# Experts on sorted token slots in DRAM, and split loads of the tower's weights

## The chip, the cores and the metric

The kernel runs on one core of one Trainium2 chip. The metric is the device time of one execution in microseconds (us). The kernel before was timed three times: 4841.60, 4844.56 and 4848.49 us, median 4844.56 us.

## The reference, cut to what matters

The input is 2 sequences of 1024 tokens, 256 numbers to a token. The first layer is an embedding, a latent attention and a tower of six local-attention layers. The second layer is a gated linear attention and a mixture of experts. The last part is the one that the change rewrites:

```python
xn = layernorm(h3)                              # per token, no gain
scores = sigmoid(xn @ gate_w.T)                 # 16 experts
top4 of scores + gate_b                         # which experts a token takes
weights = 2.5 * scores[top4] / sum(scores[top4])
expert(x) = (silu(g) * u) @ w2.T  with  g, u = split(x @ w13.T)   # 256 -> 128, 128 -> 256
out = h3 + sum over the 4 chosen experts of weight * expert(xn) + shared_expert(xn)
```

The 16 routed experts and the one shared expert have the same size. All arithmetic is float32.

## The kernel before, in words

A tile is 128 tokens (the partitions) by 256 numbers. There are 8 tiles in each of the 2 sequences, 16 in all. The program is a row of stages, each with its own tensors and with a barrier of the five engines behind it. Inside a stage every engine follows its own list of instructions, and an engine waits where the code says `wait_ge` on a semaphore. All plain DMAs are issued by SyncE (SP) on one queue in the order of its code.

The tower (`local_tower`) runs 96 units (6 layers, 8 tiles, 2 sequences) in a software pipeline: in each slot TensorE handles five units at different ages. At the last tile of a layer SP loads the next layer's weights into the same buffers. `load_wff` (L998 to L1014) issues seven DMAs on one semaphore, `wff_in`: w1, b1, b2, the two norm vectors, and w2 in two parts. It is called in `slot` (L1092) after the unit's last contraction (`contracted`). The first unit of the new layer waits for all seven in `keep_yT` (L1416), `expand`, `keep_gate` and `keep_x1`. `move_values` and `keep_values`, which shift the windowed values by DMA, stand ahead of it on SP.

The linear attention (`gla_stage`) loads its 13 constants and then, as `later`, the experts' weights w13 (4352 KB) and w2 (2176 KB) on the same queue. Behind them on SP stand the inputs of its second token tile, issued inside its loop when `h2_ready` of the first tile is up (L1829). VectorE adds them in `norms` (L2092).

`moe_route` (L2222 on) works in four rounds of four tiles. VectorE takes the statistics of a tile, GpSimd the reciprocal root, TensorE turns the normalised tile and multiplies it by the gate weights, ScalarE applies the sigmoid, and VectorE picks the four largest of 16 with `max` and `match_replace` and normalises the weights into `comb_all`, which is zero for an expert that is not chosen.

`moe_experts` (L2404 on) runs every token tile through all 17 experts, two experts to a step, one tile of each sequence to an iteration, eight iterations. In a step TensorE multiplies the turned tile by w13 of two experts (`gate_up`, L2502), turns the hidden tiles of an earlier step (`turn`, L2512), and adds the result of w2 to one bank for the whole tile (`down`, L2521). ScalarE does silu (L2545) and copies the turned hidden tile (L2552), VectorE multiplies by the other half and by the token's weight (`weigh`, L2573) and adds the residual at the end of a tile (L2581). A dynamic address is used here for the row of the tile only, from a loop counter.

An indirect DMA, in which each of 128 partitions names its row in DRAM, is used once in this kernel: the embedding's 16 gathers, issued by GpSimd (L272).

Of the kernel before, what the change touches and what calls it, by code (L numbers as in the profile page):

```python
# [24 lines left out]
P = 128  # L25
# [798 lines left out]
def local_tower(nc, ident_dram, trig_dram, band_dram, shift_dram, h_dram, scale_dram, wqkv_dram, wo_dram,  # L824
# [30 lines left out]
    with ExitStack() as ctx:  # L855
# [66 lines left out]
        wqkv_in, wo_in, wff_in = sem("wqkv_in"), sem("wo_in"), sem("wff_in")  # L922
# [56 lines left out]
        def _(sp):  # L979
# [18 lines left out]
            def load_wff(l):  # L998
                w2_l = w2_dram[bass.ds(l, 1), :, :]
# [6 lines left out]
                with nc.allow_non_contiguous_dma(reason="256 gains and biases, one to a partition"):  # L1006
                    sp.dma_start(lng[:, :], lng_dram[bass.ds(l, 1), :].rearrange("l (c p) -> p (l c)", p=P))\
                        .then_inc(wff_in, 16)
                    sp.dma_start(lnb[:, :], lnb_dram[bass.ds(l, 1), :].rearrange("l (c p) -> p (l c)", p=P))\
                        .then_inc(wff_in, 16)  # L1010
                sp.dma_start(w2[:, 0:FC - 1, :], w2_l[:, 0:(FC - 1) * P, :].rearrange("l (c p) n -> p (l c) n", p=P))\
                    .then_inc(wff_in, 16)
                sp.dma_start(w2[0:FTAIL, FC - 1, :], w2_l[:, (FC - 1) * P:F, :].rearrange("l p n -> p (l n)"))\
                    .then_inc(wff_in, 16)  # L1014
# [58 lines left out]
            def slot(end, mid, seen, front, ahead, new_layer=None):  # L1073
# [33 lines left out]
            load_keep(0)  # L1107
            sp.wait_ge(consts_set, 1)
            load_wff(0)
# [35 lines left out]
        def _(pe):  # L1145
# [134 lines left out]
            def expand(u, b, g):  # L1280
                k = 2 * u + b
                if g == 0:
                    pe.wait_ge(s["yT_begun"], nth("yT_begun", k))
                    pe.wait_ge(wff_in, 16 * 7 * ((u >> TILE_BITS) + 1))
# [71 lines left out]
        def _(act):  # L1356
# [58 lines left out]
            def keep_yT(u, b):  # L1415
                act.wait_ge(wff_in, 16 * 7 * ((u >> TILE_BITS) + 1))  # L1416
# [47 lines left out]
        def _(dve):  # L1464
# [91 lines left out]
            def keep_gate(u, b, j):  # L1556
                k = 2 * u + b
                if j == 0:
                    dve.wait_ge(wff_in, 16 * 7 * ((u >> TILE_BITS) + 1))
# [64 lines left out]
        def _(pool):  # L1624
# [33 lines left out]
            def keep_x1(u, b):  # L1658
# [5 lines left out]
                pool.wait_ge(wff_in, 16 * 7 * ((u >> TILE_BITS) + 1))  # L1664
# [557 lines left out]
def moe_route(nc, ident_dram, h3_dram, gate_w_dram, gate_b_dram, h3_all, xT_all, comb_all):  # L2222
# [3 lines left out]
    LANES = 4  # L2226
    ITERS = NB * T // P // LANES
    EXPERTS = gate_w_dram.shape[1]
# [3 lines left out]
    ROUTE_SCALE = 2.5  # L2232

    with ExitStack() as ctx:
        ctx.enter_context(nc.cleanup_on_exit())
        def sb(name, shape, dt=F32):
            return ctx.enter_context(nc.sbuf_tensor("mr_" + name, shape, dt))

        def sem(name):
            return nc.alloc_semaphore("mr_" + name)  # L2240

        def each(name, shape):
            return [sb(f"{name}{b}", shape) for b in range(LANES)]

        ident = sb("ident", [P, P])
        gate_w = sb("gate_w", [P, KC, EXPERTS])
        gate_b = sb("gate_b", [P, EXPERTS])
        minus_half = sb("minus_half", [P, 1])
        stats, mv, ve, rstd = each("stats", [P, 6]), each("mv", [P, 2]), each("ve", [P, 1]), each("rstd", [P, 1])
        xn, xT = each("xn", [P, D]), each("xT", [P, KC, P])  # L2250
        scores, biased = each("scores", [P, EXPERTS]), each("biased", [P, SLOTS])
        best, chosen = each("best", [P, WIDE]), each("chosen", [P, WIDE])
        marked, taken, total = each("marked", [P, SLOTS]), each("taken", [P, EXPERTS]), each("total", [P, 1])
        t_bank = [ctx.enter_context(nc.psum_tensor(f"mr_t{b}", [P, 512], F32)) for b in range(LANES)]
        g_bank = [ctx.enter_context(nc.psum_tensor(f"mr_g{b}", [P, 512], F32)) for b in range(LANES)]
        const_in, h3_in, filled = sem("const_in"), sem("h3_in"), sem("filled")
        NAMES = ["stats_ready", "mv_ready", "ve_ready", "rstd_ready", "xn_ready", "t_full", "xT_ready", "xT_kept",
                 "g_full", "scores_ready", "biased_ready", "best_ready", "chosen_ready", "marked_ready", "taken_ready",
                 "weights_ready", "total_ready", "inverse_ready", "comb_ready"]
        s = [{n: sem(f"{n}{b}") for n in NAMES} for b in range(LANES)]  # L2260
        act_gate, dve_gate, pool_gate = sem("act_gate"), sem("dve_gate"), sem("pool_gate")

        def now(i):

            return i + 2

        def rows(b, i):
            return bass.ds(b * ITERS + i, 1)

        block = ctx.enter_context(nc.Block())  # L2270

        @block.sync
        def _(sp):
            for b in range(LANES):
                for n in NAMES:
                    sp.sem_inc(s[b][n], 1)
            sp.dma_start(h3_all[:, :, :], h3_dram.rearrange("b (i p) d -> p (b i) d", p=P)).then_inc(h3_in, 16)
            for dst, src in ((ident[:, :], ident_dram), (gate_w[:, :, :], gate_w_dram.rearrange("(c p) n -> p c n", p=P)),
                             (gate_b[:, :], gate_b_dram.partition_broadcast(P))):
# [419 lines left out]
```

## Time and profile before

| | |
|---|---|
| median of three runs | 4844.56 us |
| the profiled execution: time | 4848.85 us |
| the profiled execution: span, first to last instruction | 4847.1 us |
| TensorE busy | 4427.5 us, 91% of the span |
| VectorE, ScalarE, GpSimd busy | 65%, 55%, 39% |
| mean granted TensorE clock | 0.960 of 2.4 GHz |
| tower | about 780 to 3840 us |
| linear attention | 3840 to 4385 us |
| routing and experts | 4385 to 4847 us |

The span is one execution taken by the profiler. Busy shares are averages over stages with different limits, so each stage is read alone. Lines are written L1147; tensors carry a prefix for the stage (lt the tower, ga the linear attention, mr the routing, me the experts).

### The profile page before, as it was taken

How to read it: one execution, taken by the hardware profiler on the slowest of the kernel's cores; microseconds unless marked ns; L12 is line 12 of the kernel's file. 1: busy time of each engine (PE TensorE's matmuls, PEld its weight loads, DVE VectorE, ACT ScalarE, POOL GpSimd, SP SyncE). 2: the span in 40 equal slices, each digit the busy share in tenths (PEclk: the TensorE clock that was granted, in tenths of full speed). 3: DMA queues.
4: the chain of work that ended last, by engine and by line, in shares of the span. 5: the costliest groups of instructions: out<-in, count | busy, mean ns of one | idle time of the engine just before them, and what ended most of it. 6: DMA issues, size and time to landing. Idle time of an engine off the chain costs nothing. (4 is left out here: it accounts for less than half of the span.)

```text
span 4847.1 us, 95079 instructions
## 1 busy us (share of the span) xinstructions
PE 4427.5 (91%) x29952; PEld 2913.7 (60%) x29952; DVE 3154.7 (65%) x5591; ACT 2648.4 (55%) x7286; POOL 1908.3 (39%) x1604
## 2 busy tenths in 40 slices
PE   4689994999999999999999999999999688885999
PEld 2443333666666666666666666666666466663666
DVE  4465544777777777777777777777777466664222
ACT  1224442777767776777677767776777333332222
POOL 1001113555545555555455555554555133331000
PEclk9799997999999999999999999999999899996999
DMA  0000003111121112111211121112111200000000
GB/s 18 0 2 1 1 1 139 34 34 34 32 86 34 34 34 92 34 32 31 86 34 34 34 92 34 34 32 60 34 34 32 103 16 13 13 9 21 5 5 6
DMA packets 142249, 169.91 MB, mean 35 GB/s; under 512 B 34215, under 2 KB 123930, under 8 KB 140252
## 3 DMA queue, kind: packets, MB, share of 16 engines
q1 hardware_dynamic: 141404, 168.44, 12.2%
q8 instruction: 38, 0.62, 0.1%
q0 software_dynamic: 768, 0.53, 0.0%
q14 instruction: 39, 0.32, 0.0%
HBM read 99.01 MB, written 20.99 MB: 25 GB/s over the span
## 5 line engine op out<-in xcount | busy, mean ns | idle before, releaser
L1147 PE MATMUL lt_a<-lt_wqkv,lt_xsT 128*128 (+1 forms) x2304 | 1106.6, 603 | 2.6 <-ACT lt_xsT L1360 2.6
L1650 POOL TENSOR_TENSOR lt_turn_s<-lt_raw,lt_rot_s 128x512 f32<-128x512 f32 x384 | 662.1, 1745 | 1050.4 <-DVE lt_ss L1490 1050.4
L1398 ACT ACTIVATE lt_sm<-lt_sm,lt_minus_max 128x128 f32<-128x128 f32 x1536 | 594.1, 396 | 1.1
L1147 PEld LDWEIGHTS lt_a<-lt_wqkv,lt_xsT 128*128 128x128 f32 x2304 | 401.5, 191 | 312.5 <-issue 297.3
L1655 POOL TENSOR_TENSOR lt_rn<-lt_ss,lt_minus_half 128x16 f32<-128x16 f32 x192 | 560.4, 2919 | 0.0
L1147 PE MATMUL lt_o<-lt_w,lt_yT 128*128 128x341 f32 x1536 | 481.5, 457 | 16.0 <-ACT lt_yT L1419 16.0
L1368 ACT ACTIVATE lt_raw<-lt_a 128x512 f32<-128x512 f32 x384 | 228.3, 595 | 445.8 <-PE lt_a L1147 443.0
L1488 DVE TENSOR_REDUCE lt_ss<-lt_turn_s 128x16 f32<-128x1024 f32 x192 | 233.2, 1215 | 310.1 <-issue 168.3
L1147 PEld LDWEIGHTS lt_o<-lt_w,lt_yT 128*128 128x128 f32 x1536 | 287.8, 193 | 179.0 <-issue 48.5
L1147 PE MATMUL lt_o<-lt_wo,lt_oT 128*128 128x256 f32 x1536 | 347.2, 379 | 0.0
L1498 DVE TENSOR_TENSOR lt_turn_c<-lt_raw,lt_rot_c 128x1024 f32<-128x1024 f32 x192 | 335.2, 1746 | 0.0
L1147 PEld LDWEIGHTS lt_o<-lt_wo,lt_oT 128*128 128x128 f32 x1536 | 291.8, 190 | 39.6
L1506 DVE TENSOR_TENSOR lt_turn_c<-lt_turn_c,lt_turn_s 128x1024 f32<-128x1024 f32 x192 | 234.9, 1223 | 120.3 <-POOL lt_turn_s L1650 120.2
L634 ACT ACTIVATE ma_pT<-ma_t 128x512 f32<-128x512 f32 (+3 forms) x384 | 167.7, 488 | 252.4 <-PE ma_t L547 142.5
L1398 ACT ACTIVATION_READ_ACCUMULATOR lt_sm<-lt_sm,lt_minus_max 128x1 f32 x1536 | 299.6, 195 | 0.0
L1472 DVE TENSOR_TENSOR lt_sm<-lt_s,lt_band 128x512 f32<-128x512 f32 x384 | 246.5, 683 | 69.0 <-PE lt_s L1147 53.2
L1514 DVE TENSOR_TENSOR lt_turn_c<-lt_turn_c,lt_rn 128x1024 f32<-128x1024 f32 x192 | 258.3, 1365 | 17.2 <-POOL lt_rn L1655 8.6
L1147 PE MATMUL lt_s<-lt_w,lt_fT 128*128 128x256 f32 x1152 | 264.7, 379 | 0.6 <-ACT lt_fT L1430 0.6
L2502 PE MATMUL me_bank_g<-w,me_xT 128*128 128x512 f32 (+1 forms) x576 | 255.9, 571 | 9.4 <-DMA me_ident<-in_ident 9.4
L2573 DVE SCALAR_TENSOR_TENSOR me_hidden<-me_bank_g,me_comb,me_silu 128x128 f32<-128x128 f32 x272 | 83.6, 346 | 274.7 <-ACT me_silu L2545 274.7
L1480 DVE TENSOR_REDUCE lt_minus_max<-lt_sm 128x4 f32<-128x512 f32 x384 | 243.4, 675 | 0.0
L1407 ACT ACTIVATE lt_pT<-lt_p 128x512 f32<-128x512 f32 x384 | 206.6, 589 | 62.1 <-PE lt_p L1231 62.1
(265 smaller groups left out, 8695.1 us busy)
## 6 DMA issues: line engine op xcount, KB each, us to landing
lt_v_back<-lt_v SPq DMA_DIRECT2D x192, 256.0 KB, 2.9
lt_wqkv<-in_ffn_wqkv SPq DMA_DIRECT2D x6, 3072.0 KB, 14.8
lt_xs<-tower_rows SPq DMA_DIRECT2D x192, 64.0 KB, 1.8
lt_x<-tower_rows SPq DMA_DIRECT2D x96, 128.0 KB, 2.0
tower_rows<-lt_out_tile SPq DMA_DIRECT2D x96, 128.0 KB, 1.7
lt_w<-in_ffn_w SPq DMA_DIRECT2D x6, 1364.0 KB
lt_trig<-in_trig SPq DMA_DIRECT2D x48, 128.0 KB, 2.1
lt_wo<-in_ffn_wo SPq DMA_DIRECT2D x6, 1024.0 KB, 5.6
```

Of the source, the lines that this page charges most:

```text
L1147: return nc.tensor.matmul(out, lhsT, rhs, start=start, stop=stop)
L1368: nc.scalar.activation(raw[b][:, half, heads, :].rearrange("p h d -> p (h d)"), a_bank[j][:, :], ACT.Copy)
L1398: last = nc.scalar.activation(tile, tile, ACT.Exp, bias=minus_max[b][:, r, e, i:i + 1], accum_out=total[:, r, e, i:i + 1])
L1472: nc.vector.tensor_tensor(sm[b][:, r, e, :, :], s_bank[e][:, :].rearrange("p (i n) -> p i n", n=SEEN), band[:, :].unsqueeze(1).to_broadcas ...
L1480: nc.vector.reduce_max(minus_max[b][:, r, e, :], sm[b][:, r, e, :, :], AX, negate=True)\
L1488: nc.vector.reduce_sum(ss[:, half, :], turn_s[:, half, :, :], AX).then_inc(s["squares_summed"], 1)
L1498: nc.vector.tensor_tensor(turn_c[:, half, :, :], raw[b][:, half, :, :], rot_c[:, half, :].unsqueeze(1).to_broadcast([P, HEADS, HD]), ALU.m ...
L1506: nc.vector.tensor_tensor(turn_c[:, half, :, :], turn_c[:, half, :, :], turn_s[:, half, :, :], ALU.add)\
L1514: nc.vector.tensor_tensor(both, both, rn[:, half, :].unsqueeze(2).to_broadcast([P, HEADS, HD]), ALU.mult)\
L1650: last = nc.gpsimd.tensor_tensor(turn_s[:, half, :, first:first + H2], raw[b][:, half, :, other:other + H2], rot_s[:, half, first:first + ...
L1655: nc.gpsimd.tensor_tensor(rn[:, half, :], ss[:, half, :], minus_half[:, :], ALU.pow)\
L2502: last = nc.tensor.matmul(g_bank[r][:, 0:cols], xT[b][:, c, :], w13[:, c, experts(p).start:experts(p).stop, :].rearrange("p e n -> p (e n) ...
```

## The change

**Experts.** One function replaces `moe_route` and `moe_experts`. The two sequences are two groups. Routing takes a group's 8 tiles at once. Then each group gets a table of 6144 rows (48 tiles of 128) in DRAM, sorted by expert, with each expert's rows rounded up to whole tiles. A token's slot is the count of tokens ahead of it with the same expert (TensorE, by a triangular matrix of ones) plus the expert's first slot. GpSimd scatters each normalised token tile to its four slots by 4 indirect DMAs, 32 to a group. Then 48 tiles to a group run through one expert each, whose number TensorE reads from a tensor in SBUF into a register; 8 tiles to a group run through the shared expert. Results go to a second table in DRAM, and GpSimd gathers them back, 4 indirect DMAs to a token tile, after all 48 stores of the group have landed. VectorE adds them with the weights. The code is written out, not looped. The rows of the first table are cleared beforehand: 12 DMAs of 1 MB, from a DRAM tensor of zeros, are appended to `later` in `gla_stage`.

**Tower.** `load_wff` keeps five DMAs and is called as soon as the unit's last `hidden_kept` and `x1_kept` are up, ahead of `move_values` and `keep_values`; w2's two DMAs become `load_w2` on a semaphore of its own, `w2_in`, at the old place. `contract` waits for `w2_in`; the other waits go from 7 to 5 DMAs.

```diff
             def slot(end, mid, seen, front, ahead, new_layer=None):
...
+                if new_layer is not None:
+                    sp.wait_ge(s["x1_kept"], nth("x1_kept", 2 * u + b))
+                    sp.wait_ge(s["hidden_kept"], nth("hidden_kept", 2 * u + b, 3))
+                    load_wff(new_layer)
                 M(move_values)
                 V(keep_values)
                 if new_layer is not None:
                     sp.wait_ge(s["contracted"], nth("contracted", 2 * u + b))
-                    sp.wait_ge(s["x1_kept"], nth("x1_kept", 2 * u + b))
-                    load_wff(new_layer)
+                    load_w2(new_layer)
...
             def contract(u, b, scores_ahead):
                 k = 2 * u + b
+                pe.wait_ge(w2_in, 16 * 2 * ((u >> TILE_BITS) + 1))
...
             def keep_yT(u, b):
-                act.wait_ge(wff_in, 16 * 7 * ((u >> TILE_BITS) + 1))
+                act.wait_ge(wff_in, 16 * 5 * ((u >> TILE_BITS) + 1))
...
-def moe_route(nc, ident_dram, h3_dram, gate_w_dram, gate_b_dram, h3_all, xT_all, comb_all):
-def moe_experts(nc, ident_dram, w13, w2, h3_all, xT_all, comb_all, out_dram):
...
+    PER = T * TOP // P + EXPERTS
+    RT = GROUPS * PER
+    LOADS, STORES, GATHERS = 4, 4, 4
+    ITEMS = [("shared", i) for i in range(TILES)] + [("routed", k) for k in range(RT)] + \
+            [("shared", TILES + i) for i in range(TILES)]
+    MIX_AT = {TILES + PER + 5 * i + 10: i for i in range(TILES)}
...
+            def load(k):
+                if k % PER == 0:
+                    sp.wait_ge(scattered[k // PER], 16 * TILES * TOP)
+                if k >= LOADS:
+                    sp.wait_ge(x_turned, k - LOADS + 1)
+                sp.dma_start(xg[k % LOADS][:, :], x_rows[k // PER][(k % PER) * P:(k % PER + 1) * P, :]).then_inc(loaded[k % LOADS], 16)
+            def store(k):
+                sp.wait_ge(y_drained, ITEMS.index(("routed", k)) + 1)
+                sp.dma_start(y_rows[k // PER][(k % PER) * P:(k % PER + 1) * P, :], ys[k % STORES][:, :]).then_inc(stored[k % STORES], 16)
...
+            for g in range(GROUPS):
+                pool.wait_ge(s["slots_ready"], g + 1)
+                for i in range(TILES):
+                    for j in range(TOP):
+                        pool.indirect_dma_start(
+                            out=x_rows[g],
+                            out_offset=bass.IndirectOffsetOnAxis(
+                                ap=slot_of[g][:, i, j:j + 1].bitcast(mybir.dt.uint32), axis=0),
...
+            for i in range(GROUPS * TILES):
+                g, r = i // TILES, i % GATHERS
+                if i % TILES == 0:
+                    for q in range(STORES):
+                        pool.wait_ge(stored[q], 16 * (g + 1) * PER // STORES)
+                if i >= GATHERS:
+                    pool.wait_ge(mixed, TOP * (i - GATHERS + 1))
+                for j in range(TOP):
+                    pool.indirect_dma_start(
+                        out=got[r][:, j, :], out_offset=None, in_=y_rows[g],
...
+            def gate_up(n):
+                kind, k = ITEMS[n]
+                if n >= 2:
+                    pe.wait_ge(hidden_ready, n - 1)
+                if kind == "routed":
...
+                    experts[n] = nc.values_load(expert[g][0:1, k % PER:k % PER + 1], engines=[mybir.EngineType.PE],
...
+                    pe.wait_ge(x_kept, k + 1)
+                    x = [xgT[k % 2][:, c, :] for c in range(KC)]
+                    w = [w13[:, c, bass.ds(experts[n], 1), :].rearrange("p e n -> p (e n)") for c in range(KC)]
...
+            for n in range(-2, N + 1):
+                if n + 2 < N:
+                    turn_x(n + 2)
+                if 0 <= n + 1 < N:
+                    gate_up(n + 1)
+                if 0 <= n < N:
+                    turn_h(n)
+                if n >= 1:
+                    down(n - 1)
...
+            for n in range(-1, N + 1):
+                if 0 <= n < N:
+                    keep_h(n)
+                if n + 1 < N:
+                    gated(n + 1)
+                if n >= 1:
+                    keep_y(n - 1)
+                if n in MIX_AT:
+                    mix(MIX_AT[n])
+            for i in range(TILES, GROUPS * TILES):
+                mix(i)
...
         gla_stage(nc, *gla_inputs, h3_dram,
+                  [(w13[:, :, :, :], w13_dram.rearrange("(c p) e n -> p c e n", p=P)), (w2[:, :, :], w2_dram)] +
+                  [(x[n, :, :], zeros) for x in cleared for n in range(x.shape[0])])
```

Of an item, `turn_x` turns its 128x256 rows (2 transposes), `gate_up` multiplies by its expert's w13, `turn_h` turns the hidden tile, `down` multiplies by w2. ScalarE copies the turned rows (`keep_x`) and does silu (`gates`); VectorE copies the turned hidden tile (`keep_h`), multiplies (`gated`) and copies the result (`keep_y`). `mix` is four dependent VectorE operations of 128x256 on a gathered tile; the eight of the first group stand among the items of the second, one after every fifth item.

## Rows read from the trace of the kernel before

**Rows 1.** Busy time by stretch: routing, then experts; count behind x, clock, DMA share.
```profile
4384.60:4460.80 76.20, 21.81 (x96) 18.76 (x96) 33.91 (x235) 20.02 (x41) 16.14 (x36) 0.53 0.10 32
4460.80:4847.10 386.30, 382.67 (x1392) 236.29 (x1392) 89.63 (x288) 100.50 (x295) 7.63 (x28) 0.99 0.02 5
```

**Rows 2.** The chain of waits that ended last: its shares of the span, by line.
```profile
by line: PE me_bank_g L2502 4.9%; PE me_bank_y L2521 2.4%; PE me_bank_t L2512 0.6%; DMA me_ident<-in_ident 0.0%; issue 0.0%; DVE me_y L2581 0.0%; SPq L2467 0.0%; SPq L2464 0.0%; DVEq L2581 0.0%; SPq L2460 0.0%; SPq L2461 0.0%; SPq L2468 0.0
```

**Rows 3.** Timeline of TensorE in the experts: start us, us, operation, count.
```profile
4470.47 1.88 PE L2502 MATMUL me_bank_g<-w,me_xT 128*128 128x512 f32 x4
4472.19 0.38 PE L2512 MATMUL me_bank_t<-me_ident,me_hidden 128*128 128x128 f32 x2
4472.41 1.03 PE L2521 MATMUL me_bank_y<-w,me_hT 128*128 128x256 f32 x4
4473.27 1.88 PE L2502 MATMUL me_bank_g<-w,me_xT 128*128 128x512 f32 x4
```

**Rows 4.** PE's sequencer on a register operation (ns min/median/max), and the matmuls beside it.
```profile
L1164 PEldq FUSED_REGOPS  x46: 51/51/57, 865.2 to 3674.2; - x46
...
864.11 3.62 PE L1147 MATMUL lt_o<-lt_wo,lt_oT 128*128 128x256 f32 x16
```

**Rows 5.** The tile `lt_keep`, 0.5 KB from DRAM: us to landing.
```profile
DMA to landing us min/median/max: 1.5/1.6/14.9
```

**Rows 6.** Indirect DMAs on GpSimd, second and last of 16, and their landing.
```profile
24.54 1.00 POOL L272 DMA_INDIRECT emb_rows<-in_embedding,mp_rows  x1 [0.30 <-issue]
...
42.78 1.00 POOL L272 DMA_INDIRECT emb_rows<-in_embedding,mp_rows  x1 [0.30 <-issue]
...
emb_rows<-in_embedding,mp_rows POOLq DMA_INDIRECT x16, 2.5
```

**Rows 7.** Timeline of the routing stage: its first instruction, statistics, gate matmuls, `max`.
```profile
4387.78 0.06 DVE L2284 MEMSET mr_minus_half<- 128x1 f32 x1 [3.36 <-PEq L1721]
...
4401.37 1.41 DVE L2295 BATCH_NORM_STATS2 mr_stats<-h_all 128x6 f32 x4 [12.74 <-DMA mr_gate_b<-in_gate_b]
...
4406.59 3.43 PE L2385 MATMUL mr_g<-mr_gate_w,mr_xT 128*128 128x16 f32 x16
...
4410.44 0.71 DVE L2321 MAX8 mr_best<-mr_biased 128x8 f32<-128x24 f32 x4
```

**Rows 8.** Groups by line and shape: VectorE and ScalarE in the experts; busy us, mean ns.
```profile
L2573 DVE SCALAR_TENSOR_TENSOR me_hidden<-me_bank_g,me_comb,me_silu 128x128 f32<-128x128 f32 x272 | 83.6, 346 | 274.7 <-ACT me_silu L2545 274.7
...
L2581 DVE TENSOR_TENSOR me_y<-me_bank_y,h_all 128x256 f32<-128x256 f32 x16 | 6.7, 419 | 23.8 <-PE me_bank_y L2521 23.8
...
L2545 ACT ACTIVATE me_silu<-me_bank_g 128x128 f32<-128x128 f32 x16 | 4.4, 278 | 20.8 <-PE me_bank_g L2502 20.8
```

**Rows 9.** A 128 KB store of the experts' stage: issues, KB each, us to landing.
```profile
out<-me_y SPq DMA_DIRECT2D x16, 128.0 KB, 1.7
```

**Rows 10.** Linear attention: landing of 128 KB loads at L1801, the second tile's load, its use.
```profile
DMA to landing us min/median/max: 2.0/2.1/15.8
...
3866.70 0.35 SPq L1801 DMA_DIRECT2D ga_h<-h_rows  x1
...
3924.45 0.74 DVE L2092 TENSOR_TENSOR ga_h<-ga_h,ga_tower 128x256 f32<-128x256 f32 x2
```

**Rows 11.** Ten microseconds of the linear attention's loads, columns as in rows 1; last number GB/s.
```profile
3860.00:3870.00 10.00, 0.66 (x2) 0.29 (x2) 2.75 (x10) 0.07 (x1) 1.84 (x4) 0.50 1.05 415
```

**Rows 12.** Waits in the whole run: PE at the tower's expansion, ACT for the weights; us, times.
```profile
PE lt_o L1147 <- ACT lt_yT L1419: 16.0, 8, 3.0
...
  ACT lt_yT L1419: 24.5, 5
```

**Rows 13.** TensorE's clock in the first attention stage, two neighbouring stretches.
```profile
120.00:125.00 5.00, 1.84 (x13) 1.15 (x11) 4.08 (x13) 2.00 (x5) 1.07 (x2) 1.00 0.00 0
125.00:130.00 5.00, 3.21 (x14) 2.71 (x14) 1.60 (x3) 0.59 (x1) 0.00 (x0) 0.53 0.00 0
```

**Rows 14.** One GpSimd operation of the tower, ns min/median/max.
```profile
L1650 POOL TENSOR_TENSOR lt_turn_s<-lt_raw,lt_rot_s x384: 1252/1294/2253, 808.4 to 3764.0; 128x512 f32<-128x512 f32 x192
```

More of the change, by code:

```diff
@@ L2404, in moe_experts @@
[L2404 to L2418 removed]
+    GROUPS = NB
@@ L2445, in moe_experts @@
[L2445 to L2453 removed]
+        order = sb("order", [P, 2, P])
@@ new lines, in moe_stage @@
+        weights, total = group("weights", [TILES, EXPERTS]), group("total", [TILES])
+        comb = group("comb", [TILES, EXPERTS])
+        ahead = group("ahead", [TILES + 1, EXPERTS])
+        over, tiles_of = group("over", [EXPERTS, TILES]), group("tiles_of", [EXPERTS])
+        part, base = group("part", [EXPERTS, EXPERTS]), group("base", [EXPERTS])
+        until = group("until", [EXPERTS])
+        place = group("place", [TILES, EXPERTS])
+        own = group("own", [TILES, WIDE])
+        slot_of = group("slot_of", [TILES, TOP], mybir.dt.int32)
@@ new lines, in moe_stage @@
+        same, weight = group("same", [TILES, TOP, EXPERTS]), group("weight", [TILES, TOP])
+        below = [sb(f"below{g}", [1, PER, EXPERTS]) for g in range(GROUPS)]
+        expert_f = [sb(f"expert_f{g}", [1, PER]) for g in range(GROUPS)]
+        expert = [sb(f"expert{g}", [1, PER], mybir.dt.int32) for g in range(GROUPS)]
+        xg = [sb(f"xg{r}", [P, D]) for r in range(LOADS)]
+        xgT = [sb(f"xgT{r}", [P, KC, P]) for r in range(2)]
+        silu = [sb(f"silu{r}", [P, INTER]) for r in range(2)]
@@ L2526, in _, with mm @@
-            pe.wait_ge(const_in, 16)
-            with pe.Fori(0, TILES) as i:
-                for n in range(len(STEPS) + 3):
-                    if n < len(STEPS):
-                        gate_up(i, n)
-                    if 0 <= n - 2 < len(STEPS):
-                        turn(i, n - 2)
-                    if 0 <= n - 3:
-                        down(i, n - 3)
+            def mm(out, lhsT, rhs, start=True, stop=True):
+                return nc.tensor.matmul(out, lhsT, rhs, start=start, stop=stop)
@@ new lines, in turn_h, with down @@
+            def turn_h(n):
+                pe.wait_ge(hidden_ready, n + 1)
+                if n >= 2:
+                    pe.wait_ge(h_kept, n - 1)
+                nc.tensor.transpose(t_bank[n % 2][:, 0:P], hidden[n % 2][:, :], ident[:, :]).then_inc(h_turned, 1)
+            def down(n):
+                kind, k = ITEMS[n]
+                pe.wait_ge(h_kept, n + 1)
+                if n >= 2:
+                    pe.wait_ge(y_drained, n - 1)
+                w = w2[:, SHARED, :] if kind == "shared" else \
+                    w2[:, bass.ds(experts[n], 1), :].rearrange("p e n -> p (e n)")
+                mm(y_bank[n % 2][:, 0:D], hT[n % 2][:, :], w).then_inc(y_full, 1)
@@ new lines, in mix @@
+            def mix(i):
+                g, r = i // TILES, i % GATHERS
+                dve.wait_ge(gathered[r], 16 * TOP * (i // GATHERS + 1))
+                dve.wait_ge(s["weight_ready"], g + 1)
+                dve.wait_ge(y_drained, ITEMS.index(("shared", i)) + 1)
+                for j in range(TOP):
+                    if j:
+                        dve.wait_ge(mixed, TOP * i + j)
+                    nc.vector.scalar_tensor_tensor(h3[:, i, :], got[r][:, j, :], weight[g][:, i % TILES, j:j + 1],
+                                                   h3[:, i, :], ALU.mult, ALU.add).then_inc(mixed, 1)
@@ new lines, in _ @@
+            nc.vector.memset(minus_half[:, :], -0.5)
+            for g in range(GROUPS):
+                nc.vector.memset(biased[g][:, :, :], LOWEST)
+                nc.vector.memset(chosen[g][:, :, :], LOWEST)
+                nc.vector.memset(ahead[g][:, 0, :], 0.0).then_inc(filled, 1)
+            dve.wait_ge(filled, GROUPS)
+            statistics(0)
+            statistics(1)
+            norm(0)
+            norm(1)
+            dve.wait_ge(const_in, 80)
+            select(0)
+            lay_out(0)
@@ new lines, in _ @@
+            select(1)
+            lay_out(1)
+            for g in range(GROUPS):
+                number_tiles(g)
+                combine(g)
+                weigh_slots(g)
+            for n in range(-1, N + 1):
[9 more added lines that the diff above has]
+                mix(i)
```

635 lines of the change are left out of this document (321 added, 314 removed).

## The prediction, made before the change was run

> **What bounds the kernel now.** I read the busy time by stretch first, then the chain that ended last, then the timeline of the stage that is rewritten. Routing takes 76.2 us and the experts 386.3 us, 462.5 us together [rows 1]. In the experts TensorE is busy 382.67 of 386.30 us at a clock of 0.99, while VectorE and ScalarE work about a quarter of the time; the chain that ended last runs through the expert matmuls alone [rows 1, 2]. So this stage ends when TensorE has done its list, and only a shorter list or a longer wait changes it. Routing is the reverse: TensorE works 21.81 of 76.20 us at a clock of 0.53 [rows 1], and the time is a chain of short steps from engine to engine. In the tower TensorE stops at layer ends: it waited 8 times and 16.0 us for `lt_yT`, and ScalarE's wait for the feed-forward weights is 24.5 us in 5 [rows 12]. In the linear attention I read only when the second tile's inputs land and when they are used [rows 10].
>
> **The change, part by part.** The sum is made against the profiled execution, 4848.85 us, of which the span is 4847.1 and 1.75 lie around it. That execution is 4.3 us above the median of three, 4844.56.
>
> *The experts' list.* From start to start, a step of two experts takes 1.72 us for `gate_up`, 0.22 for the two transposes and 0.86 for `down`, 2.80 us, so 1.40 us an expert and 0.11 a transpose [rows 3]. Before, 16 tiles by 17 experts are 272 x 1.40 = 381 us. After, 16 shared items cost 22.4 us, and 96 routed items cost 1.40 and two more transposes, 1.62 us each, 155.5 us. Rounding to whole tiles per expert is in the 96; 4 of 16 experts alone would be 64.
>
> *The register.* For each routed item TensorE's sequencer reads the expert's number from SBUF, and it can hand out nothing until it has it. No row shows such a read. The nearest rows are a register operation, 0.05 us [rows 4], and a DMA of half a kilobyte from DRAM, 1.6 us [rows 5]. It is a memory round trip, but on no queue; I take the middle, 0.83 us, and keep both ends. The sequencer hands out 16 pairs of weight load and matmul in at most 865.2 - 864.11 = 1.09 us [rows 4], 0.07 a pair. An item has 9 pairs (2, 4, 1 and 2 in order), 0.6 us, and some 8 waits and 4 register operations at 0.05, another 0.6: 1.2 us. So an item takes the larger of 1.62 us and 1.2 us plus the read: 2.04 us at my value, 1.62 at the low end (hidden behind the array), 2.8 at the high end. Then 96 x 2.04 = 195.8 us.
>
> The Trainium skill (DMA: Bandwidth & Descriptors, Latency and other measured facts) gives a `tensor_load` a floor of about 600 ns. By that the item would be 1.8 us and the time 4716 us; no run here shows it yet.
>
> *Do the other engines keep up?* VectorE copies 128x128, multiplies 128x128 and copies 128x256 per item: 2 x 0.35 + 0.42 = 1.12 us; ScalarE copies 128x256 and applies silu to 128x128, 0.28 us, together under 0.7 [rows 8]. SP has a load and a store per item. All are under 2.04, at no cost while TensorE needs that long. The eight `mix` among the items add 4 x 0.42 and four waits, some 2.1 us each, to VectorE: 3.2 us in that item, 1.2 over, 9 us in all (0 to 17). Loads run four items ahead, 8 us, and land in 2.1 [rows 10].
>
> *Scatter.* An indirect DMA takes GpSimd 1.00 us and 0.30 to the next: 15 steps in 42.78 - 24.54 + 1.30 = 19.54 us, 1.30 each, landing after 2.5 [rows 6]. 32 to a group are 41.7 us. The first group's scatter can't be hidden: the shared items of group 0, 11 us, and VectorE's remaining slot arithmetic are all there is to do. The second group's runs beside the first group's items. I take the gather's price for the scatter, the only indirect row; half to double it is 20 to 80 us.
>
> *Gather.* The first group's runs beside the second group's items. The second group's waits until the last of its 48 stores has landed; only 8 shared items (11 us) lie beside 41.7 us, and the chain waits for all of it.
>
> *Routing.* From the last store of the attention (4384.6) to the first instruction of the next stage are 3.2 us [rows 7]. SP no longer sets 76 semaphores before its first DMA. Half of the 2 MB lands some 5 us after that (all of it took 9 [rows 7]), 8 us after the start. VectorE does 16 statistics at 0.35, 16 aggregates at 0.1 and normalises 8 tiles at 0.41: 11 us. TensorE's gate of 8 tiles is 32 matmuls at 0.21 = 6.9 us, partly behind it, then `max` of 8 tiles at 0.18 [rows 7], `match_replace` taken as 0.25 and eight dependent additions, about 6.5 us in all, a count on TensorE, about 1.5, and nine dependent steps of slot arithmetic, about 5: estimates, of the size of the steps in rows 7 and 8. The scatter begins about 40.5 us after 4384.6 (32 to 50), where routing as a whole took 76.2.
>
> *Sum of the last stage:* 40.5 + 41.7 + 2.5 (landing) + 2.1 (first load) + 195.8 + 9.3 (mixes) + 4 (last item through the pipeline) + 1.7 (store, [rows 9]) + 41.7 + 2.5 + 2.1 (last mix) + 1.7 (last store) + 0.7 = 346.3 us, against 462.5: **116.2 us less.**
>
> *Clearing the table.* 12 DMAs of 1 MB, 12.6 MB, stand on SP's queue between w2 and the second tile's inputs. The queue is first in, first out: that load was issued at 3866.70 and landed after 15.8 us, behind w13 and w2, so the queue was clear at 3882.5 [rows 10]. Weights ran at 415 GB/s into SBUF [rows 11]. From DRAM to DRAM no row exists. At 415 GB/s the clearing ends at 3912.8, before VectorE wants the inputs at 3924.45 [rows 10], and costs nothing. If DRAM has to carry both sides and the rate halves, it ends at 3943.1, the four loads land at 3944.4, and VectorE, and behind it the tile, wait 20 us. I take the second, **20 us more**, once, as both ends of the copy are in the same memory; range 0 to 50.
>
> *The tower.* SP issues w1, b1 and the rest about 13 us earlier, when the unit's last expansion is drained, ahead of `move_values` and `keep_values`, which wait for later events. 2.2 MB at 415 GB/s are through in 5 us, before the values' DMAs. w2 is needed a unit later. Five stops of about 2.8 us are gone: **14 us less** (0 to 24.5, ScalarE's wait [rows 12]). Next in line is TensorE itself.
>
> In all 4848.85 - 116.2 + 20 - 14 = **4739 us**.
>
> **The rivals.** (1) *The read is hidden:* an item takes 1.62 us, 40 us less, 4699 us. For it speaks that the sequencer runs ahead of the array [rows 4]; against it that each item waits for its own results first. (2) *The read is a full round trip to memory,* 1.6 us: 2.8 us an item, 73 us more, 4812 us. (3) *GpSimd is slowed by VectorE.* A GpSimd operation of 1.25 us took up to 2.25 in the tower beside VectorE [rows 14]; in rows 6 VectorE was idle. If the 1.00 us of an indirect DMA became 1.8 in the exposed scatter and gather, each would take 26 us more: 4791 us. The Trainium skill (SBUF — State Buffer, SBUF: two separate sides) speaks against the change here: GpSimd writes these descriptors through a port that some VectorE operations lock. (4) *Slower: the read paces the stage.* At 96 items the whole gain of 110 us is used up when an item takes 2.04 + 1.15 = 3.2 us, a read of 2.0 us. If the read takes as long as an indirect DMA to land, 2.5 us [rows 6], the item takes 3.7 us and the kernel 4898 us. TensorE would then idle 2 us in every item, and the clock fell to 0.53 behind 5 us with only 1.84 busy [rows 13], but even at 1.2 GHz an item's 3.2 us of array work plus the read is no better. Against it: a register operation is 0.05 us, and no queue is crossed. (5) *The clearing costs more than 50 us:* at 130 GB/s it ends at 3979, 55 us late and 35 more than I took, 4774 us.
>
> **How the numbers follow.** Forecast, an item of 1.8 to 2.4 us: 0.42. Hidden: 0.22. Full round trip: 0.14. GpSimd slowed: 0.09. Clearing slow: 0.05. Read paces, slower: 0.08. The range from 4690 to 4815 takes in the first five. This kernel's measurement can tell about 0.2% (10 us) from no change. Slower by more is rival 4, with a little for several costs together, 0.09; within 0.2% lies a read near 2.0 us, 0.04; faster 0.87. Relative to the median of three, 4739 is 2.2% less.
>
> **What would show it.** Right: the gap between routed items' first matmuls is near 2.0 us, with TensorE idle ahead of each `gate_up` and not ahead of `turn_h`; GpSimd's 32 indirect DMAs span 42 us each; TensorE's last matmul lies some 40 us ahead of the end; the waits for `lt_yT` at five layer ends are gone; the second tile's sum in the attention starts some 20 us later. Wrong: an item of 1.6 or over 2.5 us, indirect DMAs far from 1.3 us, or an exposed scatter that isn't followed by the items. If VectorE or SP ends the waits of the items instead, the model of the sequencer is wrong and not only the read's price.

## The result, and the profile of the changed kernel

The changed kernel takes **4659.24 us** (median of 4 runs, 4656.53 to 4660.06) against 4846.52 (4841.6 to 4849.19): a ratio of 0.9614, interval 0.9597 to 0.963. The forecast was 4739, with a range from 4690 to 4815. The direction was right; the gain of 187 us is 1.7 times the 110 forecast, and the time lies below the range.

Profiled execution against profiled execution, 4848.85 and 4659.61 us, the spans differ by 189.2. The starts of the last stores of each stage divide them:

| stretch | before, us | after, us | difference | forecast |
|---|---|---|---|---|
| start to the tower's first store | 898.0 | 895.9 | -2.1 | 0 |
| tower, first to last store | 2942.5 | 2915.8 | -26.7 | -14 |
| to the attention's last store | 544.1 | 543.5 | -0.6 | +20 |
| routing and experts, to the end | 462.5 | 302.7 | -159.8 | -116.2 |

The new last stage by stretch, columns as in [rows 1]: routing up to the first scatter, the exposed scatter, the routed items, the exposed gather.

```profile
4355.20:4391.90 36.70, 15.81 (x83) 15.73 (x84) 19.77 (x108) 6.15 (x10) 3.55 (x3) 0.58 0.23 72
4391.90:4437.10 45.20, 18.04 (x72) 14.53 (x71) 22.18 (x89) 3.50 (x9) 34.83 (x35) 0.63 0.29 102
4437.10:4604.50 167.40, 165.63 (x888) 137.66 (x889) 99.33 (x329) 63.24 (x195) 60.65 (x62) 0.99 0.65 199
4604.50:4657.90 53.40, 9.44 (x46) 7.17 (x44) 21.97 (x54) 1.66 (x6) 31.94 (x32) 0.63 0.41 121
```

The third row is to be read against the experts in [rows 1]: TensorE is again busy without a gap (165.63 of 167.40 us, clock 0.99), with a shorter list. In the second and fourth rows GpSimd's indirect DMAs set the time and TensorE is busy for only 18.04 of 45.20 and 9.44 of 53.40 us: the price of sorting.

Two routed items on TensorE's timeline, columns as in [rows 3] (two transposes of the rows, gate and up, the transpose of the hidden tile, down):

```profile
4443.97 0.38 PE L2452 MATMUL me_bank<-me_ident,me_xg 128*128 128x128 f32 x2
4444.19 1.03 PE L2411 MATMUL me_bank<-w,me_xgT 128*128 x4
4445.06 0.27 PE L2483 MATMUL me_bank<-me_ident,me_hidden 128*128 128x128 f32 x1
4445.16 0.60 PE L2411 MATMUL me_bank<-w,me_hT 128*128 x2
4445.60 0.38 PE L2452 MATMUL me_bank<-me_ident,me_xg 128*128 128x128 f32 x2
```

The instructions of the register read's line, on TensorE's sequencer (ns min/median/max, first to last start):

```profile
L2466 PEldq TENSOR_LOAD <-me_expert x96: 295/302/691, 4437.8 to 4597.7; - x96
```

The pitch is 4445.60 - 4443.97 = 1.63 us, the array's own 1.62, and no wait stands ahead of `gate_up`. The read that the forecast priced at 0.83 us takes 0.30.

The exposed indirect DMAs on GpSimd, scatter and gather, first and last of each 32, columns as in [rows 6]:

```profile
4391.88 1.12 POOL L2388 DMA_INDIRECT expert_rows<-me_xn,me_slot_of  x1 [19.41 <-DVE me_slot_of L2631]
...
4432.59 0.97 POOL L2388 DMA_INDIRECT expert_rows<-me_xn,me_slot_of  x1 [0.31 <-issue]
...
4607.52 0.99 POOL L2402 DMA_INDIRECT me_got<-expert_results,me_slot_of  x1 [35.02 <-DMA expert_results<-me_ys]
...
4647.92 0.99 POOL L2402 DMA_INDIRECT me_got<-expert_results,me_slot_of  x1 [0.30 <-issue]
```

The scatter spans 4432.59 + 0.97 - 4391.88 = 41.7 us, the gather 4647.92 + 0.99 - 4607.52 = 41.4: 1.31 and 1.30 from one DMA to the next, as [rows 6] had it.

In the attention, the landing of the loads of `ga_h`, of which the second tile's take longest, as in [rows 10]:

```profile
DMA to landing us min/median/max: 2.0/2.1/52.3
```

VectorE's timeline where it first uses the second tile:

```profile
3895.07 0.74 DVE L2099 TENSOR_TENSOR ga_h<-ga_h,ga_tower 128x256 f32<-128x256 f32 x2
```

Ten microseconds of the clearing, columns as in [rows 1], GB/s last:

```profile
3870.00:3880.00 10.00, 1.98 (x9) 1.99 (x10) 8.64 (x7) 1.01 (x2) 6.82 (x3) 0.72 1.00 328
```

The first of these loads was issued at 3838.85 and so landed at 3891.15; VectorE came to use it at 3895.07, 3.9 us later; the other three landed within 1.1 us of it. The copy from DRAM to DRAM ran at 328 GB/s, which makes 38.4 us for the 12.58 MB (12 copies of 1 MB): neither 415 nor half of it.

The tower's waits (total us, times, longest). In the kernel before, two rows that the forecast left out:

```profile
PE lt_s L1147 <- DVE lt_sm L1472: 9.1, 6, 2.6
DVE lt_sm L1472 <- DMA lt_band<-in_band: 15.6, 4, 4.5
```

In the changed kernel, with the wait that answers to [rows 12] first:

```profile
PE lt_o L1153 <- ACT lt_yT L1426: 1.8, 3, 0.6
PE lt_s L1153 <- DVE lt_sm L1479: 2.0, 2, 1.5
DVE lt_sm L1479 <- DMA lt_band<-in_band: 1.3, 1, 1.3
```

[rows 12] showed TensorE's 16.0 us for `lt_yT`. It also waited 9.1 us for VectorE, which waited for the band. Both are gone: 25.1 us became 3.8.

### The profile page after: what moved, and what is told of

Same layout as the page of the kernel before. It is cut to its first block and busy times, and to the rows that moved or that the text cites. A ratio compares the mean times of both kernels' runs of the same rounds, so it can differ in the third digit from the quotient of the medians.

```text
span 4657.9 us, 94650 instructions
## 1 busy us (share of the span) xinstructions
PE 4229.8 (91%) x29548; PEld 2833.7 (61%) x29548; DVE 3195.7 (69%) x5647; ACT 2601.8 (56%) x7170; POOL 2014.6 (43%) x1670
## 5 line engine op out<-in xcount | busy, mean ns | idle before, releaser
L1153 PE MATMUL lt_o<-lt_w,lt_yT 128*128 128x341 f32 x1536 | 476.7, 453 | 1.8 <-ACT lt_yT L1426 1.8
L665 POOL TENSOR_SCALAR_AFFINE_SELECT ma_pT<-ma_pT 128x128 f32<-128x128 f32 x256 | 72.7, 292 | 401.1 <-ACT ma_pT L634 398.2
L1529 DVE TENSOR_TENSOR lt_sm<-lt_sm,lt_rec 128x1024 f32<-128x1024 f32 x192 | 235.3, 1226 | 6.6
```

Of the source, the lines that this page charges most:

```text
L1153: return nc.tensor.matmul(out, lhsT, rhs, start=start, stop=stop)
L1529: nc.vector.tensor_tensor(sm[b][:, r, :, :, :], sm[b][:, r, :, :, :], rec[:, r, :, :].unsqueeze(3).to_broadcast([P, 2, QUADS, SEEN]), ALU. ...
```

## The experiments

Theory: three terms of the sum were wrong, namely the register read (hidden, not 0.83 us on the path), the clearing (hidden, not 20 us late) and the tower (two stalls gone, not one). Rivals: the steps as the prediction put them. All runs are compared with the kernel before on the same chip. The stage times come from the profiles; with unchanged code the attention took 543.5 or 547.0 us from one kernel to another, so a few microseconds are read from the stage and not from the whole.

### The tower: e1 and e2

```diff
 # e1: the kernel before with the tower's part of the diff alone
 # e2: e1, but load_wff stands where it stood
-                if new_layer is not None:
-                    sp.wait_ge(s["x1_kept"], ...)
-                    sp.wait_ge(s["hidden_kept"], ...)
-                    load_wff(new_layer)
                 M(move_values)
                 V(keep_values)
                 if new_layer is not None:
                     sp.wait_ge(s["contracted"], ...)
+                    sp.wait_ge(s["x1_kept"], ...)
+                    load_wff(new_layer)
                     load_w2(new_layer)
```

> The kernel before with the split loads of the tower's weights and nothing else. In the changed kernel two kinds of stall are gone at the five layer ends: TensorE's wait for lt_yT (16.0 us before, 1.8 after) and VectorE's wait for lt_band (15.6 before, 1.3 after). Theory A (two stalls, both from the queue that carries the weights): the tower is 26 to 27 us shorter, the profiled span 4820 us, and both waits are gone. Theory B (the prediction's step, the feed-forward stall alone, and the rest of the tower's gain from something else in the changed kernel): 14 us, span 4833. Theory C (none of it is the split): no change, 4847.

Measured: 4821.41 us against 4850.34, ratio 0.994 (0.9923 to 0.9956). The tower takes 2915.8 us, as in the changed kernel, and the waits for `lt_yT` and for VectorE are 1.8 and 2.0 us, as there. Theory A: the split alone gives the whole 26.7 us of the tower.

> The kernel before with half of the split: w2 has a semaphore of its own, so the expansion no longer waits for it, but all seven loads stay where they stood, behind the value moves and the contraction. Theory A (two stalls): w2 is 1.3 of the 2.2 MB, so its share of the 2.8 us stops goes or nearly so: TensorE's wait for lt_yT falls from 16.0 to below 6 us, while VectorE's wait for lt_band stays at 13 us or more, since the band still stands behind 2.2 MB on the queue; gain 8 to 14 us. Theory B (the shared semaphore is all of it): both waits go, 27 us. Theory C (only the place on the queue counts): 0 to 3 us.

Measured: 4852.8 us, ratio 1.0006 (0.9996 to 1.0015), nothing gained; the tower is even 3.6 us longer (2946.1). Its waits:

```profile
PE lt_s L1151 <- DVE lt_sm L1477: 20.9, 6, 4.9
PE lt_o L1151 <- ACT lt_yT L1424: 4.6, 7, 1.0
DVE lt_sm L1477 <- DMA lt_band<-in_band: 26.4, 4, 6.8
```

The stop at the expansion fell from 16.0 to 4.6 us, as theory A said, but the other grew from 9.1 to 20.9: 25.5 us in all, against 25.1. The time is theory C's, by a mechanism that no theory had: a stall turned into the next one. Both loads stand on one queue; when TensorE reaches the expansion sooner, it reaches the next scores sooner, and the band is no earlier. The semaphore alone is worth nothing; together with the earlier place on the queue, which brings the band forward as well, the tower gains its 26.7 us. The place without the semaphore was not run. At the first layer end the queue reads so before (columns as in [rows 10]; the band stands behind w1, w2 and the next layer's 3 MB of `lt_wqkv`):

```profile
1360.70 0.39 SPq L1000 DMA_DIRECT2D lt_w<-in_ffn_w  x1
...
1364.40 1.65 SPq L1013 DMA_DIRECT2D lt_w<-in_ffn_w  x1
...
1367.12 0.40 SPq L991 DMA_DIRECT2D lt_wqkv<-in_ffn_wqkv  x1
...
1371.20 0.33 SPq L1047 DMA_DIRECT2D lt_band<-in_band  x1
```

In the changed kernel the band goes out at 1364.45 and in e2 at 1365.59. These two reached the tower 2.1 and 5.1 us sooner (their first stores at 895.9 and 892.9, against 898.0), so the band is 4.6 us earlier in the one and 0.5 in the other. The stop also had a second price, in stretches of five microseconds (columns as in [rows 1]), first before, then after, the last of each beginning at about the expansion. Before:

```profile
1370.00:1375.00 5.00, 1.95 (x5) 0.83 (x4) 0.00 (x0) 1.12 (x3) 0.72 (x1) 0.96 1.05 415
1375.00:1380.00 5.00, 5.00 (x42) 3.01 (x42) 2.43 (x4) 4.98 (x21) 2.73 (x3) 0.70 0.99 399
```

After:

```profile
1368.00:1373.00 5.00, 5.00 (x47) 3.05 (x46) 2.58 (x5) 5.00 (x22) 1.85 (x2) 1.00 0.76 291
```

Before, TensorE had worked 1.95 of the five microseconds ahead of the expansion, and the granted clock of the stretch behind them was 0.70; without the stop it is 1.00. The waits give 21.3 of the 26.7 us; the matmuls of `lt_o` are busy 4.8 us less in the whole run (481.5 to 476.7). The clock is the likely cause of that, which no run tested by itself.

### The clearing: e3 and e4

```diff
 # e3: the clearing behind the second tile's loads
-            for dst, src in later:
+            for dst, src in later[:2]:
                 sp.dma_start(dst, src).then_inc(later_in, 16)
+            for b in range(NB):
+                sp.wait_ge(s[b]["h2_ready"], now(0))
+                sp.sem_inc(sp_gate, 1)
+                load(1, b)
+            for dst, src in later[2:]:
+                sp.dma_start(dst, src).then_inc(later_in, 16)
 ...
 # e4: twice the clearing
+                  [(spare[n, :, :], zeros) for n in range(12)]
```

> The changed kernel with the 12 clearing DMAs issued behind the four loads of the linear attention's second tile instead of ahead of them. Theory A (the clearing is hidden): the loads land some 16 us after issue instead of 52, and the time does not move (4657.9 us of span, within 3). Theory B (the clearing still costs some of the 20 us that the prediction gave it): up to 20 us faster.

Measured: 4662.18 us, ratio 0.9613 (0.9597 to 0.9629), the same as the changed kernel's. The loads of `ga_h` landed after at most 16.7 us, and the attention took 547.5. Theory A: in its place in the changed kernel the clearing cost nothing.

> The changed kernel with twice the clearing: 12 more DMAs of 1 MB into a table that nothing reads, on the same queue, ahead of the second tile's loads. In the changed kernel 12.6 MB took about 37.5 us behind w2 and the loads landed 3.6 us before VectorE wanted them. Theory A (the queue is first in, first out and the slack is 3.6 us): the loads land 90 us after issue, VectorE waits 34 us for them, span 4692 us. Theory B (hidden by the attention's own work anyway): no change. Theory C (half of 415 GB/s, as the prediction took): 12.6 MB take 60 us more, span 4714.

Measured: 4695.4 us, ratio 0.968 (0.9664 to 0.9696), span 4693.8, near the 4692 of theory A. VectorE's wait (total us, times, longest):

```profile
DVE ga_h L2099 <- DMA ga_tower<-tower_rows: 31.4, 2, 31.1
```

The landing of `ga_h`:

```profile
DMA to landing us min/median/max: 2.0/2.1/82.8
```

The last of the first twelve copies landed at 3887.33 and the last of the second twelve at 3926.83: 39.5 us, 319 GB/s, for the second 12.58 MB. The loads behind them landed at 3927.2; counted from the tower's last store that is 38.3 us later than in the changed kernel. The attention is 34.6 to 38.1 us longer. So the queue is first in, first out, the copy's rate is about 320 to 330 GB/s, and the cover was nearly used up: 3.9 us were left.

### The register read: e5 and e10

```diff
 # e5: the extra values are not used
-                    experts[n] = nc.values_load(expert[g][0:1, ...], ...)
+                    for _ in range(1 + (k // 8 if k < PER else 0)):
+                        experts[n] = nc.values_load(expert[g][0:1, ...], ...)
 # e10: six copies of the list, all used
+                    value = read(0)
+                    for c in range(1, 1 + k // 8 if k < PER else 1):
+                        value = value & read(c)
```

> The changed kernel with more register reads in the first group's routed items: one read of the expert's number in items 0 to 7, two in 8 to 15, and so on to six in 40 to 47; the second group keeps one. The read shows as 0.30 us on TensorE's sequencer. Theory A (an item takes the larger of the array's 1.63 us and the sequencer's 1.2 us plus its reads, at 0.30 each): pitches of 1.63, 1.80, 2.10, 2.40, 2.70 and 3.00 us, 31 us more in all, span 4689. Theory B (reads run far ahead and are hidden in any number): 1.63 throughout, 0 us. Theory C (a read stands in the way for its whole round trip, 0.83 us as the prediction took it): steps of 0.83, about 100 us more.

Measured: 4662.55 us (4659.12 to 4667.19), the changed kernel's time, and 1.63 us in every block of the first group. That says nothing on the read: the trace has 96 reads, as the changed kernel's, so those whose value nobody uses are not in the built program. e10 uses them.

> The changed kernel with more register reads that the program uses: VectorE writes six copies of the list of expert numbers, and TensorE reads one copy in the first group's items 0 to 7, two in 8 to 15, and so on to six in 40 to 47, and combines them with a bitwise and of equal numbers, one register operation (0.05 us) to a read. One read shows as 0.30 us, so each one more is 0.35. Theory A (an item takes the larger of the array's 1.63 us and the sequencer's list, 1.2 us plus the reads): pitches of 1.63, 1.85, 2.20, 2.55, 2.90 and 3.25 us, 37 us more in all. Theory B (the rest of the sequencer's list is only 0.6 us, its nine pairs of weight load and matmul): 1.63, 1.63, 1.63, 1.95, 2.30 and 2.65, 16 us more. Theory C (reads are hidden in any number): 1.63 throughout.

Measured: 4700.77 us, ratio 0.9693 (0.9678 to 0.9708); the last stage is 342.2 us, 39.5 more. Two items with six reads, on TensorE's timeline:

```profile
4530.39 0.38 PE L2452 MATMUL me_bank<-me_ident,me_xg 128*128 128x128 f32 x2
4532.43 1.12 PE L2411 MATMUL me_bank<-w,me_xgT 128*128 x4 [1.65 <-issue]
4533.39 0.27 PE L2489 MATMUL me_bank<-me_ident,me_hidden 128*128 128x128 f32 x1
4533.50 0.60 PE L2411 MATMUL me_bank<-w,me_hT 128*128 x2
4533.93 0.38 PE L2452 MATMUL me_bank<-me_ident,me_xg 128*128 128x128 f32 x2
```

Its reads:

```profile
L2467 PEldq TENSOR_LOAD <-me_expert x216: 293/303/809, 4438.8 to 4636.9; - x108
```

Here TensorE does sit idle ahead of `gate_up` (1.65 us, "issue"), as the prediction expected of the changed kernel. The mean pitch of each block of eight items, from the transposes just ahead of its first `gate_up` to those just ahead of the next block's:

| reads in an item | 1 | 2 | 3 | 4 | 5 | 6 |
|---|---|---|---|---|---|---|
| pitch, us | 1.63 | 1.66 | 2.33 | 2.53 | 2.97 | 3.44 |

So the prediction's form holds, the larger of the array and of the sequencer's list, and the read is not hidden in any number (theory C falls). The whole cost is near theory A's 37 us, but its pitches are not those measured: 1.66 instead of 1.85 with two reads, 3.44 instead of 3.25 with six. From four reads on each adds 0.46 us with its register operation; on the sequencer's timeline the reads start 0.36 us apart and the operations 0.10. Two reads fill the list to the array's 1.63, so everything in it but the reads takes about 1.66 - 2 x 0.30 - 0.05 = 1.0 us, or 0.7 by the line through the last three blocks; the prediction took 1.2. One read leaves the list 0.3 to 0.5 us under the array. The third read adds 0.67, 0.2 more than the line gives. In that block the first read of nearly every item takes 0.36 to 0.64 us instead of 0.30, and that makes the difference; why stays open.

### The mixes: e6

```diff
-    MIX_AT = {TILES + PER + 5 * i + 10: i for i in range(TILES)}
+    MIX_AT = {TILES + PER + 5 * i + 10 + j: (i, j) for i in range(TILES) for j in range(TOP)}
```

> The changed kernel with each of the eight mixes among the routed items cut into its four operations, one to an item, instead of four in one item. In the changed kernel the eight items with a mix take the second group's items from 1.63 to 1.73 us on average. Theory A (VectorE's 1.0 us and 0.5 more stay under 1.63): every item takes 1.63 us, and the stage is 4 us shorter. Theory B (the waits between the pieces, or the gather, cost it): no change, or 1 to 4 us longer.

Measured: 4657.23 us (4653.71 to 4658.77), not to be told from the changed kernel in the whole; the last stage takes 298.6 instead of 302.7 us, and every item but the first 1.63, where the changed kernel has seven of 2.10 to 2.15 and an eighth delay behind the last routed item. Theory A. The piece in its item, on VectorE:

```profile
4546.42 0.29 DVE L2663 COPY me_hT<-me_bank 128x128 f32<-128x128 f32 x1 [0.38 <-PE me_bank L2483]
4546.63 0.28 DVE L2669 TENSOR_TENSOR me_hidden<-me_bank,me_silu 128x128 f32<-128x128 f32 x1
4546.86 0.42 DVE L2681 COPY me_ys<-me_bank 128x256 f32<-128x256 f32 x1
4547.20 0.48 DVE L2692 SCALAR_TENSOR_TENSOR me_h<-me_got,me_weight,me_h 128x256 f32<-128x256 f32 x1
```

### The exposed scatter: e9

```diff
-                    for j in range(TOP):
+                    for j in range(TOP if g else 2):
...
```

This kernel leaves out half of the first group's rows.

> The changed kernel with 16 instead of 32 indirect DMAs in the first group's scatter: half of that group's rows never reach the table, so its result is not the reference's. Theory A (the scatter is on the path, and the shared items are the next thing in line): the scatter ends 20.5 us earlier, at 4411.9, but TensorE is busy with shared items until 4424.6, so the first routed item starts at 4425 instead of 4437: 12 us less, span 4646. Theory B (one to one): 20.5 us less, span 4637. Theory C (VectorE's slot arithmetic or the loads set the start of the items): 0 to 3 us less.

Measured: 4650.6 us (4647.56 to 4651.39); the last stage is 293.4 us, 9.3 less. Theory A, with 9.3 instead of its 12 us: TensorE runs from the last shared item into the first routed one without a wait (TensorE's timeline below), but the shared items end later than in the changed kernel, since the second group's gate ran at the lower clock: 6.85 us instead of 4.31.

```profile
4392.66 6.85 PE L2411 MATMUL me_bank<-me_gate_w,me_xT 128*128 128x16 f32 x32
...
4429.21 0.60 PE L2411 MATMUL me_bank<-w,me_hT 128*128 128x256 f32 x2
4429.65 0.38 PE L2452 MATMUL me_bank<-me_ident,me_xg 128*128 128x128 f32 x2
```

The scatter is on the path, and of its 45 us only about 9 can be had before the shared items take its place.

### A better version: e8, e11, e12, e13

```diff
 # e8
-    ITEMS = [("shared", i) for i in range(TILES)] + ...
+    EARLY = 13
+    ITEMS = [("shared", i) for i in range(EARLY)] + ...
... (the mixes in pieces, as in e6)
             statistics(0)
-            statistics(1)
             norm(0)
+            statistics(1)
             norm(1)
...
+            for _ in range(32):
+                mm(bank[7][:, 0:GU], w13[:, 0, SHARED, 0:P], w13[:, 0, SHARED, :])
 # e11: range(20);  e13: also norm(1) behind lay_out(0)
```

> The changed kernel with four edits to the last stage: the mixes in pieces (4 us less); 13 of the 16 shared items in the shadow of the first scatter instead of 8, so that TensorE works up to the first routed item (1.5 us less, its clock is already up); the first group's rows normalised before the second group's statistics (1.4 us less); and 32 matmuls whose result nobody reads while TensorE waits for the first rows, so that its clock is up when the transposes and the gate of routing run (10.3 us of chain at a clock of 0.5; 3 to 5 us less). Theory A: 10 to 12 us less, span 4647. Theory B (the clock falls again before the gate, or the extra matmuls delay it): 3 to 7 us less, or, if they run on past the first rows, no gain.

Measured: 4654.44 us (4651.81 to 4657.86); the last stage is 296.0 us, 6.7 less: theory B. The clock stayed up, but the 32 matmuls ran until 4375.4, past the first rows.

> The tuned kernel with 20 instead of 32 matmuls whose result nobody reads. With 32 they ran until 4375.4, some 4.5 us past the first rows, at 0.2 us for each of two passes. Theory A: 20 end at about 4370.5, when the first rows come, and the clock stays up: the last stage is 4 us shorter than the tuned kernel's 296.0, 292 us, against 302.7 in the changed kernel. Theory B (the clock falls in the gap, or the rows come later than that): no gain over 296.

Measured: 4651.66 us (4650.58 to 4654.62); the last stage is 295.3 us, so theory B in time though not in mechanism. The 20 matmuls, 40 passes on the timeline, ended in time and the clock stayed up: the transposes and the gate took 6.1 us, from 4368.57 to 4374.65, where the changed kernel took 10.3. The gain stopped at the next engine, VectorE (timelines of ScalarE and VectorE):

```profile
4374.69 0.28 ACT L2524 ACTIVATE me_scores<-me_bank 128x128 f32<-128x128 f32 x1 [1.59 <-PE me_bank L2412]
4375.80 2.67 DVE L2569 TENSOR_SCALAR me_xn<-me_h,me_mv,me_rstd 128x256 f32<-128x256 f32 x8 [1.75 <-POOL me_rstd L2383]
4378.39 0.28 DVE L2574 TENSOR_TENSOR me_biased<-me_scores,me_gate_b 128x128 f32<-128x128 f32 x1
```

> The changed kernel itself, on the same chip and in the same rounds as the tuned one: 4657 to 4661 us, its last stage 302.7 us, whatever theory.

Measured: 4661.03 us (4658.89 to 4662.83), last stage 302.8. On the same chip every run of e11 is faster than every run of this; the medians are 9.4 us apart, 0.2%.

> The tuned kernel with 20 extra matmuls, and the second group's rows normalised behind the first group's slot arithmetic. In the run before this one the first group's scores were ready at 4375.0, but VectorE took them up at 4378.4, behind the second group's normalisation. Theory A (VectorE's order now sets the start of the scatter): the scatter starts 3.4 us earlier after the stage's start and the stage is 3 to 3.5 us shorter, 292 us against 295.3. Theory B (something else is late next, the table load, or group 1's chain that TensorE waits for before the items): 0 to 1 us.

Measured: the last stage is 290.9 us, 4.4 less than e11: theory A; the whole is 4653.38 us (4645.78 to 4654.68), ratio 0.9591 (0.9578 to 0.9604), on another chip. Its last stage is 11.8 us shorter than the changed kernel's; in whole times e11 and e13 can't be told apart.

## Why the prediction was wrong

**What held.** The routed items end when TensorE has done its list; the list is 96 of them at 1.62 us by the array. The exposed scatter and gather stand on the path, at the pace of [rows 6]: forecast 41.7 us each, measured 41.7 and 41.4. Routing took 36.7 us to the scatter, forecast 40.5. The queue is first in, first out. Of the tower's stops, [rows 12] gave the size of the one for `lt_yT` rightly: 16.0 us became 1.8.

**The step that failed most: the register.** The read was priced at 0.83 us, the middle between 0.05 and 1.6; it takes 0.30. The sequencer's own work was put at 1.2 us; e10 shows 0.7 to 1.0. The item is then 1.63 us and not 2.04: 96 x 0.41 = 39 us. That is rival 1, to which the prediction gave 0.22; by e10 the form of the sum was right and the price of its term was not. The Trainium skill (DMA: Bandwidth & Descriptors, Latency and other measured facts) gives such a load a floor of about 600 ns; this trace has 302 ns in the middle, and the measurement decides. By an estimate from the page's 600 ns and the 0.7 to 1.0 us of other work, the item would still have stayed under 1.63.

**The clearing.** The term was +20 us, from half of 415 GB/s. The copy ran at 328, four fifths of the 415 and not half, so it ended inside the cover that [rows 10] gives, and cost nothing (e3).

**The tower.** One term was left out. The prediction took `lt_yT` from [rows 12] and read no other wait; TensorE's 9.1 us for VectorE, behind the band, stood in the same view. "Next in line is TensorE itself" was wrong for the first half of the change taken alone: next in line was the band (e2).

**Small terms.** The mixes cost 0.48 us an item, 3.8 in all, instead of 9.3. The prediction laid all of VectorE's excess on TensorE. In the trace of the changed kernel a mix takes 2.08 us; VectorE idles 0.77 us in an item without one, and has the multiplied tile ready 0.83 us before TensorE takes it up: 2.08 - 0.77 - 0.83 = 0.48. The end, from the last mix to the end of the span, was 5.1 us instead of 2.4.

Together: 39 + 20.6 + 12.7 + 5.5 in the mixes + 3.8 in routing, less 2.7 at the end, make 79 of the 79.4 us between 4739 and the profiled 4659.61; the 2.1 us ahead of the tower and the other terms of the stage nearly cancel.

**The rivals.** 2 and 4 (a read of 1.6 us or more) fall by the read's 0.30. 3 (GpSimd slowed by VectorE) falls too: the exposed scatter's DMAs took mostly 0.97 us, and up to 1.34 while VectorE did the slot arithmetic, 41.7 us for the 32, as much as [rows 6] gives with VectorE idle. The second group's scatter, beside the routed items, took 40.6. The rule of the Trainium skill (SBUF — State Buffer, SBUF: two separate sides), that GpSimd waits for a port that some VectorE operations lock, is seen here at most in these few tenths, 1.1 us in the 32. 5 (a clearing at 130 GB/s) falls by 328.

**The range.** Its low end took rival 1 and little more. The bounds stated for the single terms, all at their cheap ends, go further: 40 less for the read, 20 for the clearing, 10.5 for the tower, 8.5 for the scatter's start and 9.3 for the mixes make 4651. The chance that several unseen costs are all hidden was never added up.

## What to carry to other kernels

Where an engine works at 0.99 of its time, a new cost on its sequencer counts only beyond the slack beside the array: price the list against the array, and don't give an unseen step the middle of its bounds when its cheap end is no cost at all. Of a queue, read every wait of every load that stands on it: a stall removed alone was handed to the next load on the same queue, and it paid only where the transfers moved earlier as well. When several unseen terms can each be hidden, the range has to hold the case that all are.

## What the runs showed of the hardware

Four things were not expected. A register read from SBUF takes TensorE's sequencer 0.30 us, and one read in an item of 1.63 us is free; from four on, each costs 0.46 with its register operation. A copy from DRAM to DRAM on one queue ran at 319 to 328 GB/s, four fifths of the 415 from DRAM to SBUF [rows 11]. TensorE's clock was up for a stage of short steps behind matmuls that nobody reads (e11): the gate's 32 matmuls took 3.64 us instead of 6.85, and the clock read 0.99 of 2.4 GHz where the changed kernel had 0.50 (1.2 GHz). And a stop of 3 us at a layer end was followed by 5 us at a clock of 0.70, against 1.00 without the stop.
